# Gated cross-attention block on one core: the order of dummy matmuls, statistics, row sums and batch 1's quantised tiles is changed

## The diff under test

The same instructions are issued in another order. In the opening, the dummy matmuls start before the parameters arrive (20, then 12, then 16 instead of 32 in one piece), the reciprocals of the scales move ahead of half of tile 1's statistics, tile 0's `round_q1` moves ahead of half of tile 2's, the other parameters are copied earlier on ACT, and the row sums of batch 0 are made tile by tile in bank 2 instead of all at once, with the products of tiles 2 and 3 regrouped by tile. For batch 1, ACT quantises ctx chunks 8 to 10 ahead of q1 tiles 4 and 5, DVE rounds them ahead of tile 7's statistics and the q1 tiles, chunks 11 and 12 are rounded one tile sooner, chunk 13 is quantised before tile 2's `split_hi` of hw, and POOL sums four chunks instead of two ahead of tile 2's bias.

```diff
@@ the bank table
+        elif key == ("rows", 0):
+            i = 2
@@ GpSimd, in the loop over tiles
                 if t + 2 == A1_AFTER:
                     ln_coefs(0, MT + 3)
-                    for c in range(CPB, CPB + 2):
+                    for c in range(CPB, CPB + 4):
                         sum_k(c)
                 if t + 1 == A1_AFTER:
-                    for c in range(CPB + 2, 2 * CPB):
+                    for c in range(CPB + 4, 2 * CPB):
                         sum_k(c)
@@ ScalarE
             affine_q1(0)
+            act.wait_ge(params_spread, 1)
+            nc.scalar.copy(prm[:, 4:7], bank[2][:, 0:3]).then_inc(s_prm, 1)
             affine_q1(1)
...
+                if t + 1 == A1_AFTER:
+                    affine_ctx(CPB + 5)
                 split_hi(("hw", t, 0))
...
                 if t + 3 == A1_AFTER:
-                    affine_q1(MT)
-                    affine_q1(MT + 1)
                     affine_ctx(CPB)
                     affine_ctx(CPB + 1)
                     affine_ctx(CPB + 2)
+                    affine_q1(MT)
+                    affine_q1(MT + 1)
@@ VectorE
             ln_moments(0, 0)
-            ln_moments(0, 1)
+            half_stats(0, 1, 0)
             dve.wait_ge(scales_copied, 1)
             nc.vector.reciprocal(R1, S1).then_inc(s_recip, 1)
             nc.vector.reciprocal(R2, S2).then_inc(s_recip, 1)
-            ln_moments(0, 2)
+            ln_moments(0, 1, (1,))
+            half_stats(0, 2, 0)
             round_q1(0)
+            ln_moments(0, 2, (1,))
             ln_moments(0, 3)
...
                 if t + 2 == A1_AFTER:
+                    round_ctx(CPB)
+                    round_ctx(CPB + 1)
+                    round_ctx(CPB + 2)
                     ln_moments(0, MT + 3)
                     round_q1(MT)
                     round_q1(MT + 1)
-                    round_ctx(CPB)
-                    round_ctx(CPB + 1)
-                    round_ctx(CPB + 2)
                 if t + 1 == A1_AFTER:
                     round_q1(MT + 3)
-                    round_ctx(CPB + 3)
-                    round_ctx(CPB + 4)
                     round_ctx(CPB + 5)
                 finish(t)
                 if t + 2 == A1_AFTER:
                     round_q1(MT + 2)
+                    round_ctx(CPB + 3)
+                    round_ctx(CPB + 4)
@@ TensorE
+            pe.wait_ge(s_ident, 3 + 2 * (GP > G))
+            keep_busy(20)
             pe.wait_ge(s_scales, 4 * 16)
-            mm(bank[1][:, 256:260], ones_row[:, :], prow[:, 0:4], ...)
+            mm(bank[3][:, 256:260], ones_row[:, :], prow[:, 0:4], ...)
+            keep_busy(12)
             pe.wait_ge(s_param, 3 * 16)
             mm(bank[2][:, 0:3], ones_row[:, :], prow[:, 4:7], ...)
-            pe.wait_ge(s_ident, 3 + 2 * (GP > G))
             pe.wait_ge(coefs[0], 1)
-            keep_busy(32)
+            keep_busy(16)
...
             product_chunk(1, (0, 1))
+            row_sums(0, (0, 1))
             flip_q1(3)
-            product_chunk(0, (2, 3))
-            row_sums(0)
-            product_chunk(1, (2, 3))
+            product_chunk(0, (2,))
+            product_chunk(1, (2,))
+            row_sums(0, (2,))
+            product_chunk(0, (3,))
+            product_chunk(1, (3,))
+            row_sums(0, (3,))
...
+            pe.wait_ge(flip_read, read_no["rows", 0] + 1)
             second_half(0, {1: lambda: flip_early(0, 4),
```

More of the change, by code:

```diff
@@ L496, in _ @@
             act.wait_ge(scales_spread, 1)
-            nc.scalar.copy(prm[:, 0:4], bank[1][:, 256:260]).then_inc(scales_copied, 1)
+            nc.scalar.copy(prm[:, 0:4], bank[3][:, 256:260]).then_inc(scales_copied, 1)
             affine_q1(0)
+            act.wait_ge(params_spread, 1)
+            nc.scalar.copy(prm[:, 4:7], bank[2][:, 0:3]).then_inc(s_prm, 1)
             affine_q1(1)
@@ L505, in _ @@
             affine_ctx(2)
-            act.wait_ge(params_spread, 1)
-            nc.scalar.copy(prm[:, 4:7], bank[2][:, 0:3]).then_inc(s_prm, 1)
             act.wait_ge(s_prm, 1)
@@ L561, in _ @@
                 if t + 1 == A1_AFTER:
-                    affine_ctx(CPB + 5)
                     affine_ctx(CPB + 6)
@@ L822, in flip_q1, with row_sums @@
                 ins.then_inc(flipped, 1)
[L824 to L829, removed]
-                pb = flip_bank(("rows", b))
-                for m in range(MT):
+            def row_sums(b, tiles=range(MT)):
+                pb = flip_bank(("rows", b))
+                for m in tiles:
+                    if b == 0:
+                        pe.wait_ge(q1T_copied, m + 1)
+                    else:
+                        pe.wait_ge(q1_transposed[m], 16)
                     for k in range(KT):
@@ L834, in row_sums @@
                                  start=(k == 0), stop=(k == KT - 1))
-                ins.then_inc(flipped, 1)
+                if tiles[-1] == MT - 1:
+                    ins.then_inc(flipped, 1)
             def product_step(h, m, k):
@@ L998, in _ @@
             pe.wait_ge(ones_ready, 1)
+            pe.wait_ge(s_ident, 3 + 2 * (GP > G))
+            keep_busy(20)
             pe.wait_ge(s_scales, 4 * 16)
-            mm(bank[1][:, 256:260], ones_row[:, :], prow[:, 0:4], start=True, stop=True).then_inc(scales_spread, 1)
+            mm(bank[3][:, 256:260], ones_row[:, :], prow[:, 0:4], start=True, stop=True).then_inc(scales_spread, 1)
+            keep_busy(12)
             pe.wait_ge(s_param, 3 * 16)
             mm(bank[2][:, 0:3], ones_row[:, :], prow[:, 4:7], start=True, stop=True).then_inc(params_spread, 1)
-            pe.wait_ge(s_ident, 3 + 2 * (GP > G))
             pe.wait_ge(coefs[0], 1)
-            keep_busy(32)
+            keep_busy(16)
             flip_q1(0)
```

## What the kernel has to compute

```
q1  = fake_quant(layernorm(x))            # clip(round(v / s + z), 0, 255), minus z, times s
q2  = fake_quant(ctx)                     # 1024 x 1024
x   = x + tanh(g_xattn) * (q1 @ q2)
xf  = layernorm(x)
base = xf @ W_base.T + b_base
gate = softmax(xf @ W_gate.T); thr = sigmoid(xf @ W_thr + b_thr) * 0.125
w    = max(gate - thr, 0), normalised to sum 1 (kept if the sum is 0)
moe  = sum over 8 experts of w * (xf @ A_w.T) @ B_w, times 2
out = x + tanh(g_ffn) * (base + moe)
```

## Where the time went without the edit

| what | value |
|---|---|
| median of 3 runs | 191.94 us |
| the profiled execution | 191.66 us, span 189.8 us |
| outside the span | 1.86 us |
| busy, PE / DVE / ACT / POOL | 173.8 / 111.5 / 78.0 / 73.9 us |
| granted TensorE clock, mean | 1.00 |
| instructions | 2965 |

### One profiled run, no edit

How to read it: one execution, slowest core, us unless ns; L and a number is a source line. 1 busy time by engine, 2 the same in 40 slices (tenths; PEclk the granted TensorE clock), 3 DMA queues, 4 the chain that set the end, 5 groups by cost and what they waited for, 6 DMA issues and landing times.

```text
span 189.8 us, 2965 instructions
## 1 busy us (share of the span) xinstructions
PE 173.8 (92%) x1093; PEld 151.7 (80%) x1098; DVE 111.5 (59%) x280; ACT 78.0 (41%) x120; POOL 73.9 (39%) x89
## 2 busy tenths in 40 slices
PE   0498999999999997999996999999999999999992
PEld 0483546578899997999952479999999999999992
DVE  1999875989589969925955264564431521521321
ACT  2299814665976396574510116022501410500300
POOL 3470024921001574859798786053500500500400
PEclk9999999999999999999999999999999999999999
DMA  6999999998030037550220000001102002002003
GB/s 222 323 391 389 389 408 407 320 388 315 3 111 3 0 92 241 113 168 2 55 114 0 0 0 0 3 0 45 66 3 111 0 0 114 2 0 111 0 3 111
DMA packets 13694, 23.82 MB, mean 126 GB/s; under 512 B 4967, under 2 KB 6375, under 8 KB 13680
## 3 DMA queue, kind: packets, MB, share of 16 engines
q1 hardware_dynamic: 13666, 23.63, 35.0%
q10 hardware_dynamic: 14, 0.00, 0.0%
HBM read 18.39 MB, written 4.19 MB: 119 GB/s over the span
## 4 chain that ended last, share of the span: by engine, by line
PE 69%; DVE 11%; POOL 7%; ACT 5%; issue 4%; DMA 2%; ACTq 0%; DVEq 0%; POOLq 0%
PE bank L960 14%; PE bank L962 14%; PE bank L961 14%; PE bank L838 9%; POOL colacc L388 6%; DVE st L597 3%; PE bank L948 3%; PE bank L920 2%; PE bank L991 2%; PE bank L896 2%; DMA xs<-in_x_dram 2%; PE bank L985 2%; PE bank L986 2%; PE bank L984 1%; ACT q2u L452 1%
## 5 line engine op out<-in xcount | busy, mean ns | idle before, releaser
L960 PE MATMUL bank<-WTh,lnTh 128*128 128x388 f32 (+1 forms) x192 | 67.5, 351 | 0.0
L962 PE MATMUL bank<-WTh,lnTl 128*128 128x388 f32 (+1 forms) x192 | 65.1, 339 | 0.0
L961 PE MATMUL bank<-WTl,lnTh 128*128 128x388 f32 (+1 forms) x192 | 65.0, 339 | 0.0
L405 POOL TENSOR_TENSOR xs<-xs,tb 128x1024 f32<-128x1024 f32 x8 | 19.3, 2413 | 45.2 <-ACT xs L459 45.2
L960 PEld LDWEIGHTS bank<-WTh,lnTh 128*128 128x128 f32 x192 | 36.2, 188 | 0.6 <-DVE lnTl L655 0.2
L961 PEld LDWEIGHTS bank<-WTl,lnTh 128*128 128x128 f32 x192 | 36.2, 189 | 0.0
L962 PEld LDWEIGHTS bank<-WTh,lnTl 128*128 128x128 f32 x192 | 36.2, 188 | 0.0
L838 PE MATMUL bank<-q,q1T 128*128 128x512 bf16 x123 | 29.7, 379 | 1.1 <-DVE q L627 0.5
L399 POOL TENSOR_TENSOR xs<-xs,colbc 128x512 f32<-128x512 f32 x14 | 18.0, 1315 | 17.1 <-DVE xs L641 12.3
L691 DVE SCALAR_TENSOR_TENSOR xs<-bank,con,xs 128x250 f32<-128x250 f32 (+2 forms) x24 | 13.0, 569 | 19.6 <-PE bank L986 16.0
L838 PEld LDWEIGHTS bank<-q,q1T 128*128 128x128 bf16 x128 | 12.0, 98 | 14.9 <-DVE q1T L585 1.3
(11 more groups left out here) (95 smaller groups left out, 221.3 us busy)
## 6 DMA issues: line engine op xcount, KB each, us to landing
xs<-in_x_dram SPq DMA_DIRECT2D x8, 512.0 KB, 6.9
landing<-in_ctx_dram SPq DMA_DIRECT2D x8, 512.0 KB, 10.9
ring<-in_ctx_dram SPq DMA_DIRECT2D x8, 512.0 KB, 6.3
out_dram<-xs SPq DMA_DIRECT2D x7, 512.0 KB, 2.6
ring<-in_L_ffn_W_base_dram SPq DMA_DIRECT2D x4, 512.0 KB, 13.0
landing<-in_L_ffn_W_base_dram SPq DMA_DIRECT2D x4, 512.0 KB, 15.5
ring<-in_L_ffn_A_w_dram SPq DMA_DIRECT2D x1, 512.0 KB, 11.6
ring<-in_L_ffn_B_w_dram SPq DMA_DIRECT2D x1, 512.0 KB, 4.7
```

The source lines that it names most:

```text
L405: nc.gpsimd.tensor_tensor(xs[:, t, :], xs[:, t, :], tb[:, :], ALU.add).then_inc(xb_ready, 1)
L960: mm(o, hi, WTh[:, k, a:b], start=(k == 0), stop=False, skip_group_check=True)
L961: mm(o, hi, WTl[:, k, a:b], start=False, stop=False, skip_group_check=True)
L962: ins = mm(o, lo, WTh[:, k, a:b], start=False, stop=(k == KT - 1), skip_group_check=True)
```

## A guess before measuring

PE, busy 173.8 of 189.8 us, was taken as the bound, so only its holes could change. Opening 1.1, ACT 0.54 and batch 1's sums 1.7 made 3.3 us off 191.66: 188.3 profiled, 188.6 median, range 187.6 to 190.1.

## Timing with the edit

The kernel now needs 1.1% less time.

Four executions of the changed kernel took 188.53 to 190.19 us, median 189.82; four of the kernel before in the same comparison 191.32 to 192.1, median 191.85. The ratio is 0.989, 95% interval [0.9868, 0.9912]: about 2.0 us faster. The forecast was 188.6, range 187.6 to 190.1. So the sign and the range hold, and 1.2 us of the forecast gain of 3.3 is missing. The executions scatter over 1.7 us, those of the kernel before over 0.8.

What follows compares the result with a forecast made beforehand.

Steps and rivals of the forecast that it cites:

- Bound: PE is busy 173.8 of 189.8 us, so the change can only fill PE's holes or make new ones.
- Batch 1's sums: POOL's adds end at 100.8, before PE is ready at 102.52, removing PE's column-sum wait: 1.7 us gained, bounds 0 and 1.7.
- ACT's swap: ACT between tiles 0 and 1: ctx chunks ahead of q1 start the gate's exponential sooner, 0.54 us gained, bounds 0.3 to 0.7.
- VectorE's price at tile 2: Earlier rounding makes tile 2's gate maximum about 0.7 later, with 1.1 us to spare: 0, bounds 0 and 0.3 lost.
- three signs of being wrong: POOL wait of PE over 1 us; tile 2's hw transpose waits; products after 14 us start 0.43 apart.
- Opening: Two products and 24 row sums move ahead of tile 3's copy, column sums sooner: 1.1 us gained, bounds 0.5 to 1.6.
- Clock: PE's higher clock level expected from some point before tile 1's transposes: 0 against before.
- rival 3: Clock falls in PE's hole before tile 1's transposes, or isn't up yet: net 1.2 us lost, 189.8, chance 0.1.
- rivals 1 to 3: POOL stays late, 189.8, chance 0.17; VectorE sets the opening, 189.4, 0.12; clock low before tile 1's transposes, 189.8, 0.1.
- Bank swap: Later alternating blocks change between banks 6 and 7, delaying the third late weight block: 0, bounds 0 and 0.3 lost.
- Sum: Whole kernel: 1.1 + 0.54 + 1.7 = 3.3 us gained, giving 188.3 profiled and 188.6 for the median.

Runs made afterwards that it cites:

- Chunk 12 in the gap: Changed kernel with 32 dummies before tile 1's transposes, chunk 12 rounded in VectorE's idle time between tile 3's lnTl and tile 2's hw low part: 188.14 us.
- filled kernels: Changed kernel with more dummy matmuls than 6 between tile 0's and tile 1's transposes: 188.81 us with 32, 188.72 with 20; further variants were built on these.
- the opening alone: Kernel before with only the opening changed (dummies, statistics, row sums, banks), batch 1's part as before: 191.74 us, ratio 0.9991.
- chunk 12 late: Changed kernel with ctx chunk 12 rounded where it was before, after tile 2's gate, chunk 11 still a tile sooner: 189.83 us, ratio 0.9889.
- the changed kernel again: The changed kernel itself, unaltered, measured a second time in a later comparison: 188.69 us, ratio 0.9864; profiled in its 188.65 us execution.

## Review

### Why the prediction was right, and where it was off

- **Bound.** PE's holes were the whole matter, as forecast: what a kernel won or lost here shows as a hole of PE that came or went.
- **Batch 1's sums** (1.7 forecast): 1.79 at the column sum. The seven adds before the bias ended at 89.2, as worked out, but by luck: they began at 79.46 instead of 80.1, and an add took 1.39 us instead of 1.3. The last add ended at 102.03, not 100.8: the sum has no wait for VectorE, and POOL waited 0.63 us each for chunks 13 and 14. The margin was 0.4, a quarter of what I had.
- **ACT's swap** (0.54): 0.48 in the profile, 0.51 by experiment.
- **VectorE's price at tile 2** (0 forecast, bounds 0 to 0.3): wrong, 0.54 lost. The failed step is "chunk 12 is rounded at about 83.7 to 84.4". I let VectorE slow POOL's adds down (1.20 to 1.55 us) and left VectorE's own roundings at 0.65. Beside running adds these two took 3.23 together, so the gate maximum came 1.85 later (85.55 against 83.70), not 0.7. The 1.1 us to spare was also too much, since it was counted to PE's old time of 88.64, and with tile 1's gain PE stood there at 88.31. Chunk 12 in the gap takes the wait away, 0.39 us of 0.67 (the rest is opening). The prediction had named three signs of being wrong, and this wait is one of the two that showed.
- **Opening** (1.1): the mechanism was right. With the clock up, the column sums came 0.97 and 1.11 us sooner (19.81 and 19.67), in the filled kernels 0.71 to 1.11. From tile 2's transposes to the column sums it is 4.59 us in both profiles and was 5.52 before (15.26 to 20.78): 0.93 less, where the forecast had 1.02 for two products and 24 row sums; the remaining 0.04 and 0.18 are VectorE's chain, which comes some tenths sooner or later from one profile to the next. In the profiled execution nothing of it came through.
- **Clock** (0 forecast, rival 3 at 0.10): this is the step that failed. The forecast took the higher level to last once reached; the granted clock was 0.50 from 13.6 to 16.4 us, and the products from 14.53 on start 0.43 apart, the other sign that showed. Rival 3 had the place right, and its 1.2 us compare with 0.92 and 1.14 in the two profiles with a fallen clock. That the first median of 189.82 meets its 189.8 so closely is luck, since it also holds tile 2's loss and a poor draw; and the range holds because it was drawn to take in rivals 1 to 3. The fall happens in a part of the executions: by a recorded clock of 0.991 or less, in three of the nine of the changed kernel, eight of the twelve of the opening alone and three of the six with chunk 12 late. The Trainium skill ("TensorE: Matmul & The Clock Gate", Part 1, "What's actually happening") says that idling takes the clock down; here the profile agrees in so far as a hole stands ahead of the 0.50 in 14 to 16 us.
- **Bank swap** (0): right within 0.1. The weight load of the late block had waited 0.33 us, PE now waits 0.7 there, and its next wait, 0.4 us for a WTl, went.
- **Sum.** With the clock up, 3.3 forecast against 3.0 (188.65 by the profile of such an execution, 191.66 before): 1.1 opening, 1.8 column sum, 0 net from tiles 1 and 2, 0.1 behind the last matmul.

Left open: what decides in which executions the clock falls. It fell in the profiles with holes of 2.06 us (the changed kernel) and 1.55 (chunk 12 late), and not in those with 1.21 (the changed kernel again) and 1.10 (the opening alone), but the length is in part a result of where the clock first rose, and no run sets the two apart. Tile 0's transposes took 0.46 us in the changed kernel's first profile (9.91 to 10.37) and 0.85 in its second (9.77 to 10.62), so PE was through with its dummies at 10.87 in one and 11.47 in the other. Nor does the fall come in the hole: the granted clock was still 1.00 when PE went on at 12.93 and 12.99, and first reads lower in 13.2 to 13.6 us (changed kernel) and 14.4 to 14.8 (chunk 12 late). So filling the hole is shown to prevent the fall, and the hole's length alone is not shown to cause it. Nor does the recorded clock explain every time: executions of the changed kernel took 188.53, 188.69 and 189.39 us at 0.997 and 190.19 at 0.999, and two of the opening alone 191.34 and 191.78 at 1.00. The tail of 0.2 us outside the matmuls was not looked into.

### What to carry to other kernels

When work is taken out from in front of a wait, look for the hole that TensorE then has and what runs behind it: dummy matmuls that end just before the awaited data cost nothing here (20 of them) and were worth about a microsecond against the executions in which the clock fell. When two kernels differ by tenths, split their profiles at a common point before giving the difference to the line that was changed. When GpSimd's adds are moved beside VectorE's conversions, price both engines, above all what stands in VectorE's queue ahead of a latency chain. Put conversions into VectorE's known waits rather than ahead of a gate's maximum.

### What the runs showed of the hardware

VectorE's conversion of 128x1024 from uint8 to bf16 took 0.68 us alone (two in 1.28) and 1.65 queued behind running adds of POOL, a slowdown of 2.4; POOL's add went from 1.16 to 1.5. One conversion in the kernel with chunk 12 in the gap took 2.90 us, beside POOL's bias add from 88.10 to 90.97:

```profile
88.10 2.87 POOL L407 TENSOR_TENSOR xs<-xs,tb 128x1024 f32<-128x1024 f32 x1
...
88.61 2.90 DVE L630 TENSOR_SCALAR q<-q2u 128x1024 bf16<-128x1024 uint8 x1
```

Which engine began first matters. The conversion of chunk 12 in that kernel started at 86.44, ahead of POOL's next add, and took 0.69 us as if alone; that add, from 86.65 on, took 1.49.

The Trainium skill ("SBUF — State Buffer", "Who interferes with whom") says that VectorE in a two-port mode and GpSimd contend for one pair of ports, that whoever issues first has it for the whole instruction, and that the other blocks. The trace agrees: 2.90 is near the 2.36 us for which the bias add still ran and its own 0.68 together, 1.65 is 0.68 plus most of an add of 1.2, and at 86.44 it is the add that pays. The mode of an instruction stands in no row here.

The column of the granted clock says 1.00 from the start in every profile here, though the changed kernel's 16 dummies from 8.23 to 9.91 start 0.105 us apart (1.2 GHz). It shows the later fall, not the first rise; for the first rise, go by the pitch of like matmuls.
